# Masks before roots and scales on GpSimd, integer weights converted on ScalarE, quad 1's maxima written straight into their rows

**Profiler page.** One profiled execution on the slowest core, in us unless ns is written; L12 is line 12 of the kernel. 1 busy time (PEld: TensorE's weight loads), 2 busy tenths in 40 slices (PEclk: granted clock), 3 DMA queues, 4 the chain that ended last, 5 costly groups with the idle time before them and its releaser, 6 DMA issues.

```text
span 105.9 us, 2276 instructions; the slowest of 8 cores (103.1 to 105.9 us)
## 1 busy us (share of the span) xinstructions
PE 93.1 (88%) x717; PEld 61.4 (58%) x717; DVE 73.6 (70%) x280; ACT 49.8 (47%) x118; POOL 47.5 (45%) x101
## 2 busy tenths in 40 slices
PE   4879999969994929999998999979998999999960
PEld 1236867536450303544443646968867998999950
DVE  4626706999996843799997794397356788976571
ACT  2306241248872016899492797527697300133300
POOL 6940299861099887799635000080223002034231
PEclk9999999999999985999999999999999999999999
DMA  1920045622110102100300000000000000000001
GB/s 10 214 97 0 24 104 111 242 60 54 50 40 2 49 6 52 49 3 2 75 0 6 0 3 6 0 0 0 0 0 0 6 0 0 0 0 6 25 28 50
DMA packets 3763, 3.63 MB, mean 34 GB/s; under 512 B 952, under 2 KB 3176, under 8 KB 3752
## 3 DMA queue, kind: packets, MB, share of 16 engines
q1 hardware_dynamic: 3032, 1.99, 7.5%
q10 hardware_dynamic: 592, 1.38, 5.1%
q0 software_dynamic: 128, 0.13, 0.6%
HBM read 1.64 MB, written 0.26 MB: 18 GB/s over the span
## 4 chain that ended last, share of the span: by engine, by line
PE 61%; DVE 15%; POOL 10%; DMA 4%; ACT 3%; issue 3%; POOLq 1%; SPq 0%; ACTq 0%
DVE summed L716 9%; PE bank_s L1169 6%; PE bank_s L959 6%; PE bank_ctx L977 5%; DMA wq<-wq_in 4%; PE bank_s L1130 4%; POOL scales L503 4%; POOL nrm L499 4%; PE bank_s L939 3%; PE bank_s L1179 3%; DVE neg_max L727 2%; PE bank_s L853 2%; PE bank_misc L1010 2%; PE bank_s L1086 2%; PE bank_s L860 2%
## 5 line engine op out<-in xcount | busy, mean ns | idle before, releaser
L716 DVE CUSTOM_DVE_ANT_0 summed<-bank_s,fence 128x384 bf16<-128x384 f32 (+2 forms) x64 | 27.4, 485 | 8.4 <-PE bank_s L939 8.4
L529 POOL TENSOR_TENSOR rstd<-mv,minus_half 128x1 f32<-128x1 f32 x16 | 8.7, 549 | 37.7 <-DVE mv L795 37.5
L613 ACT ACTIVATE probs<-bank_s 128x512 f32<-128x512 f32 x40 | 21.1, 604 | 8.8 <-PE bank_s L959 8.6
L959 PE MATMUL bank_s<-qk_all 128*128 128x384 bf16 (+2 forms) x64 | 14.1, 317 | 0.0
L977 PE MATMUL bank_ctx<-probs,v_aug 128*9 128x512 f32 (+3 forms) x128 | 10.8, 443 | 3.6 <-POOL probs L520 3.6
L939 PE MATMUL bank_s<-qk_all 128*128 128x384 bf16 (+2 forms) x64 | 13.4, 309 | 0.1
L959 PEld LDWEIGHTS bank_s<-qk_all 128*128 128x128 bf16 x64 | 5.6, 103 | 6.7 <-issue 3.4
L798 DVE TENSOR_SCALAR xn<-bank_s,mv,rstd 128x128 f32<-128x128 f32 x16 | 6.5, 409 | 3.8 <-POOL rstd L529 3.6
L520 POOL TENSOR_SCALAR_AFFINE_SELECT probs<-probs 128x512 f32<-128x512 f32 x12 | 7.3, 629 | 2.8 <-ACT probs L613 2.7
L939 PEld LDWEIGHTS bank_s<-qk_all 128*128 128x128 bf16 x64 | 5.2, 100 | 5.7 <-DVE row_max L716 2.4
L1169 PE MATMUL bank_s<-h_sb,pw 128*128 128x128 f32 x42 | 7.9, 298 | 0.0
(11 more groups left out here) (176 smaller groups left out, 191.4 us busy)
## 6 DMA issues: line engine op xcount, KB each, us to landing
qk_all<-parts SPq DMA_DIRECT2D x40, 32.0 KB
wi<-wi_in ACTq DMA_DIRECT2D x1, 576.0 KB, 4.9
wabc<-wabc_in ACTq DMA_DIRECT2D x1, 384.0 KB, 5.7
xT<-xT_in ACTq DMA_DIRECT2D x1, 256.0 KB, 3.4
out<-xn SPq DMA_DIRECT2D x4, 64.0 KB, 1.6
qk_all<-parts ACTq DMA_DIRECT2D x4, 32.0 KB
qk_all<-parts POOLq DMA_DIRECT2D x4, 32.0 KB, 2.4
w<-w_in SPq DMA_DIRECT2D x1, 80.0 KB, 5.4
```

The costliest lines, as they stand in the source:

```text
L529: nc.gpsimd.tensor_tensor(rstd[:, stage, i:i + 1], mv[:, stage, i, 1:2], minus_half[:, :], ALU.pow)._wait_ge(s_aggr[stage], i + 1).then_in ...
L613: nc.scalar.activation(dst, src, ACT.Exp, scale=SCALE)._wait_ge(s_s2, k + 1).then_inc(s_exp, 1)
L716: last = v.tensor_tensor_reduce(out=parts_of_tile(summed, k, tile)[b][3], in0=scores, in1=fence[:, SEQ - cols:SEQ], scale=1.0, scalar=MASK ...
L959: last = mm(dst, keys_of(n, h)[:, j * P:(j + 1) * P], queries_of(n, h)[:, j * P:SEQ], start=True, stop=not in_psum)
```

**Starting point.**

- median of 3 runs: 107.64 us (107.63 to 107.72)
- the profiled execution's own time: 107.55 us
- its span, slowest core: 105.9 us (cores 103.1 to 105.9)
- busy TensorE, its weight loads: 93.1 us (88%), 61.4 us (58%)
- busy VectorE, ScalarE, GpSimd: 73.6, 49.8, 47.5 us
- chain that ended last, by engine: PE 61%, DVE 15%, POOL 10%, DMA 4%, ACT 3%, issue 3%, POOLq 1%
- costliest group: VectorE's reduction of the scores: 64 x 485 ns and more, 27.4 us

**Task.**

```python
x = layernorm(x + attention(x))   # 16 heads of 8, causal, low-rank keys and values
x = layernorm(x + ffn(x))         # x@U1@V1 + b1, gelu, @U2@V2 + b2
x = layernorm(x + recurrence(x))  # A, B, C = W / sigma(W); h = h @ A.T + x @ B.T; y = h @ C.T
x = layernorm(x + glu(x))         # (silu(x @ Wg.T) * (x @ Wu.T)) @ Wd.T, weights int32 / 127

# sigma(W): 10 power iterations
def body(u, _):
    v = W.T @ u
    v = v / (norm(v) + 1e-12)
    u = W @ v
    u = u / (norm(u) + 1e-12)
```

**Modification.** Quad 1 joins `DIRECT`, so its maxima are copied by head and not by a transfer. The conversion of the integer weights goes from nine instructions on GpSimd to three on ScalarE. On GpSimd the masks of quad 0 come before `even_products`, and `roots` comes after `mask(1, 0)`. The lists of all engines are in another order: `spectral(4)`, `(5)` and `(6)` come later, and `spectral(7)`, `scale_w` and `power(0)` come after the last `pv`. `copy_ctx(0)`, `copy_max(3, 0)` and `copy_max(3, 1)` go from VectorE to ScalarE.

```diff
-DIRECT = (0, 3)
+DIRECT = (0, 1, 3)
...
-LAST_MASKS = [(0, 0), (3, 0), (1, 0), (2, 0), (0, 1), (1, 1), (3, 1)]
+LAST_MASKS = [(0, 0), (1, 0), (3, 0), (0, 1), (2, 0), (1, 1), (3, 1)]
...
             def place_maxima(n, half):
+                if n in DIRECT:
+                    return
...
# GpSimd
-            def dequant(c):
-
-                nc.gpsimd.tensor_scalar(wf[:, c, :], wi[:, c, :], DEQUANT, None, ALU.mult)._wait_ge(s_wi, 16).then_inc(s_wf, 1)
...
-            even_products(); odd_products(); roots(); mask(0, 0); scale(0); scale(1); mask(0, 1); scale(2); scale(3)
-            scale(4); scale(5); scale(6); scale(7); scale(8); scale(9); scale(10); mask(0, 3); mask(0, 2); scale(11)
+            mask(0, 0); mask(0, 1); mask(0, 3); mask(0, 2); even_products(); odd_products(); mask(1, 0); roots()
+            mask(1, 1); scale(0); scale(1); scale(2); scale(3); scale(4); scale(5); scale(6); mask(1, 3); mask(1, 2)
+            scale(7); scale(8); scale(9); scale(10); mask(2, 0); mask(2, 1); scale(11); mask(2, 3); mask(2, 2)
             scale(12); scale(13); scale(14); scale(15); scale(16); scale(17); scale(18); scale(19); scale(20)
-            sigma(0); sigma(1); sigma(2); dequant(0); mask(1, 0); dequant(1); dequant(2); dequant(3); dequant(4)
-            dequant(5); dequant(6); dequant(7); mask(1, 1); mask(1, 3); mask(1, 2); dequant(8); mask(2, 0); mask(2, 1)
-            mask(2, 3); mask(2, 2); root(0, 0); root(0, 1); root(0, 2); root(0, 3); root(1, 0); root(1, 1); root(1, 2)
+            sigma(0); sigma(1); sigma(2); root(0, 0); root(0, 1); root(0, 2); root(0, 3); root(1, 0); root(1, 1)
...
# ScalarE
+            def dequant(c):
+
+                three = slice(HC * c, HC * c + HC)
+                nc.scalar.activation(wf[:, three, :], wi[:, three, :], ACT.Copy, scale=DEQUANT)._wait_ge(s_wi, 16).then_inc(s_wf, 1)
...
-            exp(5); copy_spectral(6); exp(6); exp(7); exp(8); exp(9); copy_half(1, 0); copy_half(1, 1); exp(10)
...
+            copy_w1(); place(0); place(1); load_wi(); copy_spectral(3); copy_m4(); copy_max(0, 0); copy_max(0, 1)
+            dequant(0); exp(0); exp(1); exp(2); exp(3); exp(4); copy_max(0, 2); copy_max(0, 3); exp(5); exp(6); exp(7)
+            exp(8); exp(9); copy_spectral(4); dequant(1); dequant(2); copy_max(1, 0); copy_max(1, 1); exp(10); exp(11)
+            exp(12); copy_max(1, 2); copy_max(1, 3); exp(13); exp(14); copy_spectral(5); exp(15); exp(16); exp(17)
+            copy_spectral(6); exp(18); exp(19); copy_half(2, 0); copy_ctx(0); copy_half(2, 1); exp(20); exp(21)
...
# TensorE, to the end of the attention
-            s1(0); s1(1); s1(2); spectral(3); s1(3); s1(4); s1(5); spectral(4); s1(6); warm_ctx(1); s1(7); warm_ctx(2)
...
+            s1(0); s1(1); s1(2); warm_ctx(1); warm_ctx(2); warm_ctx(3); s1(3); s1(4); spectral(3); s1(5); s1(6); s1(7)
+            warm_ctx(4); max_t(0, 0); warm_ctx(5); s1(8); warm_ctx(6); s1(9); s2(0); s2(1); s2(2); warm_ctx(7)
+            warm_ctx(8); s2(3); warm_ctx(9); s2(4); s1(10); s1(11); max_t(0, 1); s1(12); s1(13); warm_ctx(10); s2(5)
+            s1(14); s2(6); s2(7); s1(15); s2(8); s1(16); s2(9); spectral(4); s1(17); s1(18); max_t(1, 0); pv(0, 0)
+            s1(19); s2(10); s1(20); s1(21); s2(11); s2(12); s1(22); pv(0, 3); max_t(1, 1); s2(13); s1(23); s2(14)
+            s1(24); s2(15); spectral(5); s2(16); s2(17); s1(25); s1(26); s2(18); spectral(6); s2(19); s1(27); s1(28)
+            s1(29); max_t(2, 0); pv(0, 1); pv(0, 2); s1(30); s1(31); s1(32); pv(1, 0); max_t(2, 1); s1(33); s2(20)
+            s2(21); s2(22); s1(34); s1(35); s2(23); s1(36); s2(24); pv(1, 1); max_t(3, 0); s1(37); s1(38); s2(25)
+            s2(26); s2(27); ctx_t(0); s2(28); s1(39); s2(29); pv(1, 3); pv(1, 2); s2(30); s2(31); s2(32)
+            warm_scores(0); pv(2, 0); pv(2, 1); max_t(3, 1); pv(2, 3); pv(2, 2); s2(33); s2(34); s2(35); ctx_t(1)
+            s2(36); warm_scores(1); s2(37); warm_scores(2); warm_scores(3); warm_scores(4); s2(38); s2(39); ctx_t(2)
+            pv(3, 0); pv(3, 3); pv(3, 1); pv(3, 2); warm_scores(5); residual(0, 0); residual(0, 1); spectral(7)
+            last_ctx_t(0); last_ctx_t(1); residual(0, 2); residual(0, 3); ctx_back(0); power(0); ctx_back(1)
...
```

More of the change, by code:

```diff
@@ L85 @@
 WARM_START, WARM_ROWS = 5, 6
-MISC = [("spectral", 1), ("spectral", 2), ("spectral", 3), ("spectral", 4), ("max_t", 0, 0), ("spectral", 5),
-        ("max_t", 0, 1), ("spectral", 6), ("max_t", 1, 0), ("max_t", 1, 1), ("max_t", 2, 0), ("ctx_t", 0),
-        ("max_t", 2, 1), ("spectral", 7), ("max_t", 3, 0), ("max_t", 3, 1), ("ctx_t", 1), ("ctx_t", 2),
+MISC = [("spectral", 1), ("spectral", 2), ("spectral", 3), ("max_t", 0, 0), ("max_t", 0, 1), ("spectral", 4),
+        ("max_t", 1, 0), ("max_t", 1, 1), ("spectral", 5), ("spectral", 6), ("max_t", 2, 0), ("max_t", 2, 1),
+        ("max_t", 3, 0), ("ctx_t", 0), ("max_t", 3, 1), ("ctx_t", 1), ("ctx_t", 2), ("spectral", 7),
         ("power", 0), ("power", 1), ("power", 2), ("power", 3), ("power", 4), ("power", 5), ("power", 6),
@@ L530, in root @@
                                         ALU.pow)._wait_ge(s_aggr[stage], i + 1).then_inc(s_root[stage], 1)
-            even_products(); odd_products(); roots(); mask(0, 0); scale(0); scale(1); mask(0, 1); scale(2); scale(3)
-            scale(4); scale(5); scale(6); scale(7); scale(8); scale(9); scale(10); mask(0, 3); mask(0, 2); scale(11)
+            mask(0, 0); mask(0, 1); mask(0, 3); mask(0, 2); even_products(); odd_products(); mask(1, 0); roots()
+            mask(1, 1); scale(0); scale(1); scale(2); scale(3); scale(4); scale(5); scale(6); mask(1, 3); mask(1, 2)
+            scale(7); scale(8); scale(9); scale(10); mask(2, 0); mask(2, 1); scale(11); mask(2, 3); mask(2, 2)
             scale(12); scale(13); scale(14); scale(15); scale(16); scale(17); scale(18); scale(19); scale(20)
-            sigma(0); sigma(1); sigma(2); dequant(0); mask(1, 0); dequant(1); dequant(2); dequant(3); dequant(4)
-            dequant(5); dequant(6); dequant(7); mask(1, 1); mask(1, 3); mask(1, 2); dequant(8); mask(2, 0); mask(2, 1)
-            mask(2, 3); mask(2, 2); root(0, 0); root(0, 1); root(0, 2); root(0, 3); root(1, 0); root(1, 1); root(1, 2)
-            root(1, 3); root(2, 0); root(2, 1); root(2, 2); root(2, 3); root(3, 0); root(3, 1); root(3, 2); root(3, 3)
+            sigma(0); sigma(1); sigma(2); root(0, 0); root(0, 1); root(0, 2); root(0, 3); root(1, 0); root(1, 1)
+            root(1, 2); root(1, 3); root(2, 0); root(2, 1); root(2, 2); root(2, 3); root(3, 0); root(3, 1); root(3, 2)
+            root(3, 3)
         @block.scalar
@@ L669, in silu @@
                 nc.scalar.activation(sil[:, i, :, :], gate, ACT.Silu)._wait_ge(s_gate, i + 1).then_inc(s_sil, 1)
-            copy_w1(); place(0); place(1); load_wi(); copy_m4(); copy_spectral(3); copy_spectral(4); copy_max(0, 0)
-            copy_max(0, 1); exp(0); exp(1); exp(2); exp(3); copy_spectral(5); exp(4); copy_max(0, 2); copy_max(0, 3)
-            exp(5); copy_spectral(6); exp(6); exp(7); exp(8); exp(9); copy_half(1, 0); copy_half(1, 1); exp(10)
-            exp(11); exp(12); exp(13); exp(14); copy_half(2, 0); exp(15); exp(16); exp(17); exp(18); exp(19); exp(20)
@@ L674, in _ @@
[L674 to L678, removed]
@@ L679, in _ @@
-            copy_power(5); copy_input(1); copy_power(6); copy_t(1, 2); copy_power(7); copy_input(2); copy_t(1, 3)
-            copy_input(3); copy_t(2, 0); silu(0); copy_t(2, 1); copy_t(2, 2); silu(1); copy_t(2, 3); silu(2); silu(3)
+            copy_w1(); place(0); place(1); load_wi(); copy_spectral(3); copy_m4(); copy_max(0, 0); copy_max(0, 1)
+            dequant(0); exp(0); exp(1); exp(2); exp(3); exp(4); copy_max(0, 2); copy_max(0, 3); exp(5); exp(6); exp(7)
+            exp(8); exp(9); copy_spectral(4); dequant(1); dequant(2); copy_max(1, 0); copy_max(1, 1); exp(10); exp(11)
@@ new lines, in _ @@
+            exp(12); copy_max(1, 2); copy_max(1, 3); exp(13); exp(14); copy_spectral(5); exp(15); exp(16); exp(17)
+            copy_spectral(6); exp(18); exp(19); copy_half(2, 0); copy_ctx(0); copy_half(2, 1); exp(20); exp(21)
+            exp(22); exp(23); exp(24); copy_max(3, 1); copy_max(3, 0); exp(25); exp(26); exp(27); exp(28); exp(29)
+            exp(30); exp(31); exp(32); exp(33); exp(34); exp(35); exp(36); exp(37); exp(38); exp(39); gelu_table()
+            copy_spectral(7); scale_w(0); scale_w(1); scale_w(2); scale_w(3); copy_ctx_back(0); copy_power(0)
@@ L682, in _ @@
+            copy_ctx_back(1); copy_power(1); copy_power(2); copy_power(3); gelu(0); gelu(1); copy_low(0)
+            copy_power(4); gelu(2); copy_low(1); gelu(3); copy_low(2); silu_table(); copy_low(3); copy_t(1, 0)
+            copy_t(1, 1); copy_power(5); copy_input(0); copy_input(1); copy_power(6); copy_t(1, 2); copy_power(7)
+            copy_input(2); copy_t(1, 3); copy_input(3); copy_t(2, 0); copy_t(2, 1); silu(0); copy_t(2, 2); silu(1)
+            silu(2); copy_t(2, 3); silu(3)
         @block.vector
@@ L823, in _ @@
```

(61 more changed lines are left out.)

**After the run.** Change in run time: -3.9%.

The changed kernel takes 104.34 us in the median of four runs (102.75 to 104.84), beside 107.63 us for the kernel before. Two of the four runs of the changed kernel, the profiled one among them, were in a slower state of the chip, so the ratio is taken from the other two: 0.961 (95% interval 0.951 to 0.971), which comes to 107.63 x 0.961 = 103.4 us. The profiled execution took 104.84 us, with a span of 103.3 us (cores 98.7 to 103.3). The forecast was 105.3 us, 103.9 to 107.4.

What follows compares the result with a forecast made beforehand. GpSimd was taken to bound the stage from quad 0's last scores to quad 1's first exponentials. Regained 3.0 plus clock 0.6, less transposes 0.6 and new waits 0.7, gave 2.3 us: 105.3 us, 103.9 to 107.4 with 8 chances in 10.

Steps and rivals of the forecast that it cites:

- That GpSimd bounds the stage behind quad 0's scores: From quad 0's last scores to quad 1's first exponentials, GpSimd's root, scales and late masks bound; TensorE busy 7.11 of 10.70 us.
- about 3.0 us of the idle time regained: Same stage: masks ahead of the root and no transfer of quad 1's maxima regain most of TensorE's 3.59 us idle.
- The 0.6 us counted for the clock: Next stage, 10.90 us at a granted clock of 0.84: if the clock holds, up to 1.7 us gained, 0.6 counted.
- The 0.7 us for waits that a new order opens: Loss of 0.7 us set against the gain, for waits opened by the new order; no place in the kernel given.
- The tail, counted as nothing: The kernel's tail is only reshuffled, so no gain or loss was counted for it.
- The 0.6 us for eight more transposes: TensorE gets eight more small transposes, a loss of 0.6 us by the chain of waits, where eight take 0.61 us.
- The feared way to slower: GpSimd's later root, 21 scales and seven masks, near 18 us, delay inverse sigmas and hold up TensorE: 108.3 us; slower 0.16.

**Why the prediction had the sign right and the size wrong.**

**The main cause.** The gain comes from two waits of TensorE that lay one behind the other, ahead of quad 1's second scores: for quad 0's masks, which GpSimd did behind a 3.73 us root and up to eleven scales, and for the transfer of quad 1's maxima, which lands 1.8 us behind its copy. With the masks moved alone (and, with them, the inverse sigmas put behind the last product) the kernel took 0.988 of the time before, with the copy by head alone 1.002, with both and the old order of TensorE's and VectorE's lists in the attention 0.960. The whole change, with its new lists and the conversion on ScalarE, took 0.961. The stage from the first to the last reduction of the scores fell from 39.0 to 33.8 us with the two parts.

**The granted clock widened the gap between one part and both.** With the masks alone TensorE waits 2.6 us for the transfer, and the clock fell there on seven of the eight profiled cores, to a mean of 0.83 between 40 and 50 us on one; they needed 36.4 to 37.8 us for the stage, the eighth 34.9. Over the runs behind the ratios, the cores whose clock held took 103.9 us before, 101.6 with the masks alone, 103.2 with the copy by head alone and 99.4 with both. This is read from the traces; no run changed the clock alone.

**That GpSimd bounds the stage behind quad 0's scores** was right as far as it went: TensorE's busy time in that stretch rose from 7.11 to 10.37 of 10.70 us. The prediction gave both parts one price, and did not see that the transfer would take the masks' place as the bound.

**The term "about 3.0 us of the idle time regained"** was the step that failed: as the gain of the whole stage it was too small, 3.0 against 5.2 us (39.0 to 33.8 us with the masks and the copy by head alone). TensorE's idle time in the 10.7 us stretch, 3.59 us, did come back, 3.3 us of it. But the engine that paces this stage is VectorE, and it lost time in two ways. It waited: on core 5, 5.0 us from the first to the last reduction before and 1.7 us with both parts. And it was held: a negation that takes 0.17 us alone took 1.84 us there, beside three masks of quad 1 on GpSimd, and with both parts VectorE's busy time in the stage is 1.4 us less there (33.5 to 32.1 us). The prediction did not count that second part. That the held negation is worth its whole length was not tried by itself.

**The 0.6 us counted for the clock** can be neither confirmed nor refuted as a size. Cores with a fallen clock took 105.1 us before and the others 103.9, and after the change 4 of 16 had such a fall where 82 of 144 had one before, so a gain of this kind was there. In the profile before, the stage of the reductions was no longer on the two cores with a fall (39.4 and 38.2 us) than on the others (38.5 and 39.6). But on these two the held negation took 0.6 us and its second step as much, and on the others the negation took 1.5 to 2.0 us, so this does not show that a fall is free there. Where TensorE itself is the bound, a fall costs: the last products, 11.6 us behind the last reduction after the change, came at 13.5 us on the one core with a clock of 0.83 between 50 and 60 us.

**The 0.7 us for waits that a new order opens** was too small. The new lists end the reductions 2.5 us earlier still (31.3 against 33.8 us), with three copies gone from VectorE and the copy of quad 1's contexts moved out from among the reductions. They give 2.9 us back right behind them: that copy now stands behind two negations that are held until GpSimd's masks end, and TensorE waits 1.75 us for it. With the copy put ahead of the negations the kernel took 0.947 of the time before, 1.5 us less than the change. The prediction named the three copies and gave them no price, and it did not foresee this wait; that the two nearly cancel is luck.

**The tail, counted as nothing,** costs 0.5 us (33.7 to 34.2 us from the first to the last inverse deviation).

**The 0.6 us for eight more transposes** was not measured by itself: the kernel with both parts has them among its reductions, and this stage still became 5.2 us shorter.

**The feared way to slower,** sigma too late for TensorE, did not happen: its last step ends at 57.8 us and its user runs at 62.5 us.

The size comes to this: 2.3 us forecast, 107.63 x 0.039 = 4.2 us measured, and 103.4 us lies below the range's low end of 103.9.

**What to carry to other kernels.**

When an engine waits in its list for one thing, look for what its next instruction would wait for: two waits in series pay more together (4.0% here) than apart (1.2% and 0%), and a test of either alone undersells it. Before a single-part test is believed, look whether the granted clock held in it. Read the lost time of the engine that paces a stage, idle and held, over the whole of it, and not only that of the engine where the wait is most visible. In an in-order list, put the copy that frees a buffer for TensorE ahead of small operations that can be held up.

**What the runs showed of the hardware.**

**A small VectorE operation can be held for as long as GpSimd works.** The negation of 128x8 elements, SBUF to SBUF, takes 0.17 us alone, and in the changed kernel 0.62 us and in its second step 1.46 us on core 3, each ending with a pair of masks on GpSimd; on the slowest core the first took 2.15 us and ended at 52.42, where the masks ended at 52.40. It was held in the same way during GpSimd's memset: 18.89 to 20.70 us on core 3, beside a memset from 18.86 to 20.67. The reductions, which read PSUM, were not: one took its 0.42 us from 47.70 us on, beside the first pair of masks. The Trainium skill, in "SBUF — State Buffer", section "SBUF: two separate sides", says that VectorE and GpSimd share a pair of ports as an exclusive lock held for the whole instruction, for VectorE operations in a mode that uses two ports, and for those with two SBUF inputs where the GpSimd operation reads SBUF. The trace agrees: both negations stopped until GpSimd's masks were over, and the second step, which has two SBUF inputs, took its 0.17 us undisturbed at 18.95 us in the kernel before (core 3), beside a memset from 18.89 to 20.70.

**Back-to-back GpSimd instructions do not let it through.** With the copy put first, two masks of 1.21 us together held the negation for both (1.31 us); it went on when a scale began. On the slowest core of the changed kernel a scale of 0.33 us stood between two pairs of masks (at 50.89 us) and did not let it through: the negation lasted from 50.27 to 52.42. No run here separates the gap between two GpSimd instructions from the lock itself.

**The square root on GpSimd grows with the elements in a row.** 21 elements on 3 partitions took 3.73 us, and one element on 128 partitions 0.55 us (both from the profile before; one element on 3 partitions 0.57 us). An estimate from these: (3.73 - 0.57) / 20 = 0.16 us for each further element.

**The granted clock fell around waits of 1.5 to 2.6 us, but not on every core.** With the masks moved alone, all eight cores had the same 2.6 us wait of TensorE for the transfer, and seven had a fall near it; the lowest mean over 5 us was 0.66 to 0.82. With the transfer put back into the changed kernel, two waits of 1.5 to 1.7 us, it fell near them on four cores. With both waits gone, no core of the profiled run had a fall between 20 and 95 us.
